# Four PSUM banks for score maxima and two for transposed scores in a fused adaLN transformer block

### What is the reference?

```python
mod = (silu(c) @ wmod).reshape(2, 6, 1, 512)
sa, ca, ga, sb, cb, gb = mod[:, 0], ..., mod[:, 5]
ga, gb = (2 * (g >= 0) - 1) * maximum(abs(g), 0.25)   # for each of the two
h = layernorm(x) * (1 + ca) + sa
q, k, v = h @ wq.T, h @ wk.T, h @ wv.T                # 16 heads of 32
q, k = rope(q), rope(k)
p = softmax(where(causal, q @ k.T / sqrt(32), -inf))
x = x + ga * ((p @ v) @ wo.T)
h = layernorm(x) * (1 + cb) + sb
x = x + gb * ((silu(h @ w_gate.T) * (h @ w_up.T)) @ w_down.T)
```

### What does the change do?

The change gives the maxima ring four banks and `score_t` two. The bank that was the third of `score_t` becomes the fourth of the ring. The same change also moves the maxima of the first pair one to two steps earlier, and turns and places them at step 14 instead of after the projection; it issues the first `score_t` before the projection of v's tile 14; it swaps the transposes of tile 2 with the small products of the modulation; it puts the second layer norm of the last sequence tiles in units 3 to 5, and the first two sums for the second sequence one unit earlier; and it lets ScalarE take the first product of unit 1, and one weight rounding, ahead of its other work there.

```diff
-MAX_FIRST = {9: 6, 10: 6, 11: 6, 12: 2, 13: 2, 14: 2}
+MAX_FIRST = {9: 5, 10: 5, 11: 6, 12: 6, 13: 2}
+TURN_FIRST = 14
...
-RING, NW = 3, 3
+RING, NW = 4, 2
...
-LN2_IN = {1: (0,), 2: (1,), 3: (2,), 4: (3,), 5: (4, 5), 6: (6, 7)}
+LN2_IN = {1: (0,), 2: (1,), 3: (2, 3), 4: (4, 5), 5: (6, 7)}
...
-        max_bank = [bank[2][:, :], bank[3][:, :], wide[0][:, 0:TC]]
-        exp_bank = [wide[1][:, 0:TC], wide[1][:, TC:2 * TC], wide[0][:, TC:2 * TC]]
+        max_bank = [bank[2][:, :], bank[3][:, :], wide[0][:, 0:TC], wide[0][:, TC:2 * TC]]
+        exp_bank = [wide[1][:, 0:TC], wide[1][:, TC:2 * TC]]
...
-            return ps_bank(7 if (n - NI) in (5, 7) else 6)
+            return ps_bank(7 if (n - NI) in (3, 5, 7) else 6)
...
+                if st == TURN_FIRST:
+                    place_max(0)
...
-            place_max(0)
...
-            transpose_xn(2)
             pe.wait_ge(sel_done, 1)
             mod_columns(1)
+            transpose_xn(2)
...
+                if st == TURN_FIRST:
+                    turn_maxima(0)
...
             project_v(NT - 4)
-            turn_maxima(0)
             project_v(NT - 3)
             pe.wait_ge(ring_read, NRING)
             pe.wait_ge(qk_read, NQK)
-            project_v(NT - 2)
             for u in range(2):
                 score_t(0, u)
+            project_v(NT - 2)
...
             high_qk(NQK - 2)
+            take_v(NT - 4)
             high_qk(NQK - 1)
-            take_v(NT - 4)
...
+            def take_first(u, m):
+                q = 2 * u + m
+                act.wait_ge(products, 7 * q + 1)
+                after(act, sums, NSUM * q - 2)
+                nc.scalar.activation(base_sum[:, :], ps_bank(product_bank(m, 0)), ACT.Copy).then_inc(first_out, 1)
...
+                if q != 2:
+                    take_first(u, m)
...
             for u in range(NU):
+                if u == 1:
+                    take_first(1, 0)
+                    high_sums(1, 1)
...
-                    high_sums(u + 1, 1)
+                    if u:
+                        high_sums(u + 1, 1)
...
+                if st == TURN_FIRST:
+                    take_maxima(0)
...
-            take_maxima(0)
...
-                if u == NJ - 1:
+                if u == NJ - 2:
                     sum_x(1, T1)
                     sum_x(1, T2)
```

More of the change, by code:

```diff
@@ L446, in store_qk, with place_max @@
                                  tile[k % 3][:, :].bitcast(F32)).then_inc(qk_out[k % 3], 16)
+            def place_max(pair):
+                sp.wait_ge(m_rows_done, pair + 1)
+                for s in range(2):
+                    sp.dma_start(qk[pair % NV][3 * DH + s:3 * DH + s + 1, 0:2 * S].bitcast(F32),
+                                 m_rows[pair % 2][2 * NI * s:2 * NI * (s + 1), :].bitcast(F32)).then_inc(m_in[pair % NV], 16)
             sp.dma_start(c_sb[:, :], c_t[:, :]).then_inc(c_in, 16)
@@ L1125, in leave_group @@
                 seg = slice(m * TC, (m + 1) * TC)
-                act.wait_ge(products, 7 * q + 1)
-                after(act, sums, NSUM * q - 2)
-                nc.scalar.activation(base_sum[:, :], ps_bank(product_bank(m, 0)), ACT.Copy).then_inc(first_out, 1)
+                if q != 2:
+                    take_first(u, m)
                 act.wait_ge(sums, NSUM * q + 1)
```

### What did one profiled run look like?

How to read it: one execution, slowest core, us unless ns; L and a number is a source line. 1 busy time by engine, 2 the same in 40 slices (tenths; PEclk the granted TensorE clock), 3 DMA queues, 4 the chain that set the end, 5 groups by cost and what they waited for, 6 DMA issues and landing times. The chain is left out here.

```text
span 1040.1 us, 13653 instructions
## 1 busy us (share of the span) xinstructions
PE 1004.5 (97%) x4785; PEld 734.7 (71%) x4785; DVE 709.8 (68%) x1483; ACT 443.4 (43%) x799; POOL 432.5 (42%) x333
## 2 busy tenths in 40 slices
PE   5999999899999999999999899999998999999998
PEld 4687787555555555553778788888886888888887
DVE  4855676566676776661599788788888565565655
ACT  4534322355555565556363445454452222212220
POOL 1235334133332253333257666676566333222341
PEclk8999999899999999999999999999999999999999
DMA  9363556456465475434505454343464543444312
GB/s 368 107 214 102 172 158 176 122 120 132 99 137 109 102 150 119 107 69 120 167 35 189 162 203 185 150 169 112 194 233 162 188 156 135 159 162 162 113 70 81
DMA packets 40483, 152.67 MB, mean 147 GB/s; under 512 B 9040, under 2 KB 9824, under 8 KB 31328
## 3 DMA queue, kind: packets, MB, share of 16 engines
q1 hardware_dynamic: 32432, 94.66, 27.5%
q10 hardware_dynamic: 7984, 57.15, 18.8%
HBM read 96.74 MB, written 50.47 MB: 142 GB/s over the span
## 5 line engine op out<-in xcount | busy, mean ns | idle before, releaser
L1022 ACT ACTIVATE probs<-wide 128x512 f32<-128x512 f32 x288 | 152.4, 601 | 127.4 <-PE wide L674 121.3
L881 PE MATMUL bank<-x_op,w_op 128*128 128x512 f32 x768 | 181.7, 391 | 4.5 <-DVE hidden L1504 3.3
L881 PEld LDWEIGHTS bank<-x_op,w_op 128*128 128x128 f32 x768 | 143.7, 188 | 35.7 <-DVE hidden L1504 3.3
L881 PE MATMUL wide<-x_op,w_op 128*128 128x512 f32 x576 | 136.9, 391 | 1.7 <-DVE x_res L1510 1.7
L697 PE MATMUL bank<-probs,v_all 128*33 128x512 f32 (+3 forms) x768 | 137.7, 490 | 0.0
L1696 POOL TENSOR_TENSOR hid_lo<-hidden,hid_hi 128x1024 fp32r<-128x1024 f32 x32 | 79.1, 2474 | 126.1 <-ACT hid_hi L1121 126.1
L881 PEld LDWEIGHTS wide<-x_op,w_op 128*128 128x128 f32 x576 | 108.9, 189 | 24.9 <-issue 2.1
L1611 POOL TENSOR_SCALAR_AFFINE_SELECT probs<-probs 128x512 f32<-128x512 f32 (+1 forms) x80 | 44.0, 550 | 188.5 <-ACT probs L1022 188.5
L674 PE MATMUL wide<-qk 98*128 98x512 f32 (+3 forms) x384 | 115.8, 363 | 5.9 <-DMA qk<-m_rows 4.8
L1302 DVE CUSTOM_DVE_ANT_0 bank<-bank,mask 128x128 f32<-128x128 f32 (+3 forms) x160 | 78.5, 501 | 47.2 <-PE bank L651 45.3
L651 PE MATMUL bank<-qk 96*128 96x128 f32 (+2 forms) x240 | 87.7, 373 | 2.0 <-DVE negmax_b L1302 1.4
(11 more groups left out here) (174 smaller groups left out, 1809.2 us busy)
## 6 DMA issues: line engine op xcount, KB each, us to landing
w_scr<-w_op ACTq DMA_DIRECT2D x16, 1792.0 KB, 6.6
w_op<-w_scr SPq DMA_DIRECT2D x16, 1792.0 KB, 7.2
qk<-qk_scr ACTq DMA_DIRECT2D x45, 512.0 KB, 7.6
qk_scr<-roped_hi SPq DMA_DIRECT2D x32, 256.0 KB
qk_scr<-roped_lo SPq DMA_DIRECT2D x32, 256.0 KB
dn_st<-wffn_dram SPq DMA_DIRECT2D x16, 512.0 KB, 4.1
gu_st<-wffn_dram SPq DMA_DIRECT2D x7, 1024.0 KB, 5.2
x_t<-x_dram SPq DMA_DIRECT2D x16, 256.0 KB, 8.5
```

Source lines behind the costliest of these rows:

```text
L881: inst = nc.tensor.matmul(ps_bank(product_bank(m, k)), w_cols(m, wp, w, 1)[:, f * P:(f + 1) * P], x_op[x][:, (2 * xp + f) * TC:(2 * xp + f ...
L1022: nc.scalar.activation(probs[slot % NPB][:, u * TC:(u + 1) * TC], exp_bank[n % NW], ACT.Exp).then_inc(exp_done, 1)
```

### How long did it take before?

| quantity | before |
|---|---|
| median of 3 runs | 1042.92 us |
| the profiled execution | 1041.79 us |
| its span in the profile | 1040.1 us |
| TensorE matmul busy | 1004.5 us (97%) |
| VectorE busy | 709.8 us (68%) |
| ScalarE busy | 443.4 us (43%) |
| GpSimd busy | 432.5 us (42%) |
| granted TensorE clock, mean | 0.992 |

### What did the forecast say?

TensorE was taken to bound the kernel everywhere, its order fixed in the attention. Two banks +14, ring -5, first placement -5, MLP -3.5 and last pair about +2.5 gave about +3 us: 1046 us, range 1034 to 1057.

### What happened to the run time?

Slower: a run takes 1.6% more time than it did.

The changed kernel takes 1061.81 us (median of 6 runs, 1060.60 to 1064.34), and the kernel before, beside it, 1043.59 us. The ratio is 1.0162, with a 95% interval of 1.0134 to 1.0190: the change costs about 17 us. The prediction was 1046 us, with a range up to 1057.

The account below looks back on a forecast made before the run.

Parts of the forecast that it names:

- a two-bank rotation makes TensorE wait for the exponential: Attention: the third and fourth transposed pieces need the first and second exponentials, starting 0.1 to 0.2 us later, denser about 0.27.
- the side (slower): Whole kernel: slower by over 0.2%, given a chance of 0.60.
- The size of that wait, 14 us plus 2.5 for the last pair: Attention: 11 to 18 us over 72 iterations, entered as +14, and about +2.5 for the last pair without score pieces.
- the 0.15 to 0.25 that were forecast: Attention: microseconds lost per iteration with two banks, applied to all 72 iterations for 11 to 18 us.
- The fourth ring bank gives 5 us: Attention: a fourth maxima bank removes waits of score pieces on maxima, estimated at 3 to 7 us, entered as -5.
- The moves outside the attention's steady state give 8 to 10 us: First pair's earlier maxima remove a 4.8 us wait (-5); reordered MLP unit 1 removes most of 3.3 us on hidden (-3.5).
- +16.5 - 5 - 8.5: Whole kernel: two banks +14 and last pair +2.5; fourth maxima bank -5; first placement -5 and MLP -3.5; about +3.
- the two gains set against it: Attention: -5 for the fourth maxima bank; outside its steady state: -5 for the first placement, -3.5 for the MLP.
- The strongest case for the other side: Attention: hidden maxima waits give back 0.2 us in each of 72 iterations, about 1034 us; faster by over 0.2%: 0.30.

### Why was the prediction wrong?

Here an iteration is one turn of TensorE's fixed stream of two slots, with four transposed pieces of scores and, in most iterations, six score pieces between them (three in 14 of the 72, none in those of the last pair).

The main cause: with two PSUM banks for the transposed scores, TensorE may write the third transposed piece of an iteration only when ScalarE has exponentiated the first. That is never less than 1.08 us after the first piece's start in the six-piece iterations of the changed kernel (mean 1.14), while the kernel before started it after 0.86 us on average. With the third bank taken away and nothing else changed, the kernel took 1061.7 us beside 1042.8 (ratio 1.0173). With four banks for the maxima and two for the transposed scores, and nothing else changed, it took 1059.7, and with each exponential done for only half of its columns as well, 1044.1.

**That a two-bank rotation makes TensorE wait for the exponential, in each of the 72 iterations: right.** In the 70 iterations between the first and the last, the third piece starts 0.05 us after the exponential of the first has ended, every time. The forecast of the side (slower) and the stage was right, and it came from the fixed order of TensorE's stream. The Trainium skill ("Perfetto Trace Analysis", Matmuls) advises that matmul groups rotate through different banks, so that ScalarE's or VectorE's emptying of one overlaps the next group; this case agrees, and shows with 1.14 us against 0.86 that two banks are not enough for it here.

**The size of that wait, 14 us plus 2.5 for the last pair: too small.** With only the bank taken away, the stretches from the first score or transposed piece of an iteration to its first product with v grew by 20.3 us: by 10.6 in the 50 iterations with six score pieces, 6.9 in the 14 with three and 2.8 in the 6 of the last pair. The term that was mis-sized is that of the three-piece iterations. They were priced like the others, at about 0.2 us, and lose 0.49 us each.

The 0.21 us that a six-piece iteration loses lie in the 0.15 to 0.25 that were forecast, but in part by luck, since two errors in it cancel. The release was put at 0.955 us after the start of the first transposed piece: 0.44 to the start of ScalarE, and 0.515 for one exponential, as a quarter of the 2.06 us of four. But exponentials in a row overlap, and a single one lasts 0.60 us; with the 0.05 us from its end to the start of TensorE's next matmul, which was left out, the release comes after 1.09 us in the iteration that the prediction read. So the third piece starts about 0.3 us later there, and not 0.18. Part of it is given back behind the fourth transposed piece, where the score pieces now wait less for the maxima: on average the distance from the fourth piece to the products with v falls from 0.93 to 0.77 us.

**The fourth ring bank gives 5 us: wrong.** It gave 0.9 us of those stretches (182.4 us with three banks for the maxima and two for the transposed scores, 181.5 with four and two). The waits on maxima that could be seen in the kernel before stood in the same iterations in which the transposed pieces now wait for ScalarE. That wait gives VectorE time to catch up: with the bank taken away and the ring still at three, the waits of TensorE's weight loads on maxima fell from 39.7 us to 23.7, and the fourth ring bank brought them only to 22.5.

**The moves outside the attention's steady state give 8 to 10 us: wrong, they give nothing that can be measured.** With the banks put back to three and three and all moves kept, the ratio to the kernel before was 1.0016 (0.9987 to 1.0045), and the median was 3.5 us higher. The waits that were to go were replaced. The 4.8 us wait for the first pair's placed maxima became one of 3.2 us for VectorE's maxima ahead of the turn at step 14, and one of 2.9 us for pair 1's q and k, each with a stretch of lower granted clock behind it. In MLP unit 1, ScalarE's first copy now starts 1.8 us before TensorE's block of 24 products on the wide banks instead of 4.6 us after its start. But VectorE's third sum then waits 4.87 us for GpSimd's subtraction on hidden; it starts 7.78 us after the start of that block, where it was 7.81 before, so the 2.9 us wait of TensorE stays. GpSimd held that sum in the kernel before too, for the last 1.22 us of its wait.

**The sum.** +16.5 - 5 - 8.5 gave +3 us; the measured terms are about +20, -1 and 0 to +3, and the measured time is 17 to 18 us longer. They do not add up more closely than that, since each term comes from one profiled execution, and executions of the kernel before alone spread from 1042.6 to 1050.0 us. The larger error is not the wait itself (3.8 us) but the two gains set against it (12.6 us), which were read from waits of the kernel before as if nothing else stood behind them. The strongest case for the other side, that hidden waits on maxima cancel the loss, fails on the same 0.9 us.

### What carries over to other kernels?

Size a rotation of buffers by the time from the producer's start to the consumer's release (here 1.08 us or more) against the producer's own distance to its next use of the buffer (here 0.76 to 1.05 us in the iterations with six score pieces). Take the duration of a single instruction for it, and not the length of a row of them divided by their number. Price the iterations with the least work in between by themselves. Before a bank is moved, ask of each wait that is to go what would hold the engine next: a removed wait is worth only the distance to the next one. If a bank must go, move independent work of the same engine ahead of the use that waits: on four and two banks, that alone brought 1059.7 us to 1049.1.

### What did the runs show of the hardware?

Exponentials in a row overlap on ScalarE: in the kernel before, four of 512 columns begin 0.49 us apart and last 0.60 us each. The matmul that waited for one started 0.05 us after its end.

Halving the columns of an exponential from 512 to 256 took its mean duration only from 598 to 384 ns, so it has a large fixed part: with a duration linear in the columns, 256 columns are 214 ns, and 170 ns are left for none (an estimate from those two means).

A matmul behind a wait costs more than the idle time shown: in one iteration of the changed kernel 0.15 us was shown as idle, and the distance from the first to the third transposed piece grew by 0.31, from 0.78 to 1.09. The rest is the overlap with the matmul in front, 0.17 us of which was lost.
